# A vision tower on one core: attention tiled over the array's 32-row and 32-column groups

**Trace summary.** The page is one execution under the profiler, slowest core; times in us unless marked ns, Lnnn a source line. Parts: engine busy times, 40 slices in busy tenths (PEclk is TensorE's granted clock), DMA queues, the critical chain, the costliest instruction groups (busy, mean ns, idle before and its releaser), DMA issues.

```text
span 89.0 us, 1461 instructions
## 1 busy us (share of the span) xinstructions
PE 78.4 (88%) x516; PEld 60.9 (68%) x516; DVE 52.1 (59%) x144; ACT 44.2 (50%) x89; POOL 17.5 (20%) x22
## 2 busy tenths in 40 slices
PE   4999698979979799979899979699999999699970
PEld 3778367548748489856886958377676888378850
DVE  4947662338786728537814248972365888694710
ACT  0854769768647673574346464739644272400000
POOL 7811492002349910000000000000523000000000
PEclk9999999999999999999999999999999999999999
DMA  1999900160270000001100002000000000010001
GB/s 21 327 388 419 401 7 0 44 135 1 61 118 7 0 0 4 7 4 30 30 0 0 7 0 45 15 0 0 0 0 0 7 0 0 0 60 0 0 0 60
DMA packets 4330, 4.89 MB, mean 55 GB/s; under 512 B 1634, under 2 KB 3426, under 8 KB 4196
## 3 DMA queue, kind: packets, MB, share of 16 engines
q1 hardware_dynamic: 3892, 4.19, 15.4%
q10 hardware_dynamic: 432, 0.62, 2.3%
HBM read 3.48 MB, written 0.27 MB: 42 GB/s over the span
## 4 chain that ended last, share of the span: by engine, by line
PE 53%; DVE 17%; ACT 10%; DMA 8%; SPq 4%; issue 4%; ACTq 0%; DVEq 0%
PE PS L1153 14%; DMA qkv_c<-qkv_f 8%; PE PS L909 5%; PE PS L1026 5%; SPq L348 4%; PE PS L1107 4%; PE PS L1005 3%; ACT lnv L461 3%; ACT rstd L464 2%; DVE mx L691 2%; DVE prob L696 2%; PE PS L954 2%; PE PS L1141 2%; PE PS L927 2%; PE PS L963 2%
## 5 line engine op out<-in xcount | busy, mean ns | idle before, releaser
L1153 PE MATMUL PS<-hsc,weo_s 128*128 128x260 f32 x56 | 14.0, 382 | 0.0
L832 DVE TENSOR_TENSOR hsc<-hid,PS 128x520 f32<-128x520 f32 x14 | 9.4, 692 | 4.5 <-PE PS L1141 4.5
L1153 PEld LDWEIGHTS PS<-hsc,weo_s 128*128 128x128 f32 x56 | 9.9, 190 | 2.0
L909 PE MATMUL PS<-zeros 128*128 128x256 f32 (+1 forms) x30 | 9.8, 457 | 1.2 <-DVE zeros L601 1.2
L1026 PEld LDWEIGHTS PS<-v,probT 65*65 65x65 f32 x128 | 8.5, 139 | 3.0 <-ACT probT L522 2.6
L1026 PE MATMUL PS<-v,probT 65*65 65x17 f32 x128 | 8.7, 210 | 1.0 <-ACT probT L522 1.0
L691 DVE TENSOR_REDUCE mx<-PS 65x8 f32<-65x520 f32 x8 | 5.6, 696 | 6.4 <-PE PS L1005 6.4
L402 POOL TENSOR_TENSOR hsp<-hid,cb_s 128x520 f32<-128x520 f32 x2 | 2.6, 1284 | 33.5 <-ACT cb_s L565 33.5
L1005 PE MATMUL PS<-k_l,q_l 128*65 128x260 f32 x32 | 8.4, 383 | 0.0
L909 PEld LDWEIGHTS PS<-zeros 128*128 128x128 f32 x30 | 6.8, 237 | 2.3 <-DVE zeros L601 1.2
L1107 PE MATMUL PS<-flat,win_s 128*128 128x260 f32 x32 | 7.9, 385 | 0.0
(11 more groups left out here) (147 smaller groups left out, 136.8 us busy)
## 6 DMA issues: line engine op xcount, KB each, us to landing
weo_s<-weo SPq DMA_DIRECT2D x1, 1024.0 KB, 7.3
qkv_c<-qkv_f SPq DMA_DIRECT2D x8, 97.5 KB, 3.5
wtok_s<-wtok SPq DMA_DIRECT2D x2, 256.0 KB, 3.7
win_s<-win SPq DMA_DIRECT2D x1, 512.0 KB, 5.4
ctx_f<-ctx_c SPq DMA_DIRECT2D x8, 32.5 KB, 2.1
out<-o_s SPq DMA_DIRECT2D x2, 130.0 KB, 1.8
x_s<-patches ACTq DMA_DIRECT2D x1, 256.0 KB, 3.1
x_s<-patches SPq DMA_DIRECT2D x1, 256.0 KB, 4.7
```

What stands on the lines that cost most here:

```text
L832: nc.vector.tensor_tensor(hsc[:, n % 3], hid[:, h, NK:PAIRS], bank(cb_bank(e), HT).unsqueeze(1).to_broadcast([EMB, NK, HT]), ALU.mult).the ...
L909: mm(bank(b, n), zeros[:, 0:EMB], zeros[:, 0:n], start=True, stop=True)
L1153: last = mm(bank(y_bank(h), HT), weo_s[:, e, k], src[:, k], start=False, stop=(e == EXPERTS - 1 and k == NK - 1))
```

**Starting point.**

| what | value |
|---|---|
| time, median of 3 | 91.64 us |
| the profiled execution's own time / its span | 90.78 us / 89.0 us |
| PE (TensorE matmul) busy, instructions | 78.4 us (88%), 516 |
| PEld (TensorE weight load) busy | 60.9 us, 516 |
| DVE (VectorE) busy | 52.1 us (59%) |
| ACT (ScalarE) busy | 44.2 us (50%) |
| granted TensorE clock | 1.00 in every slice |
| normalised rows of half 0 ready / first scores start | 13.6 us / 22.5 us |
| half 0 ready for the experts (`flat`) | 52.4 us |
| residual products and output products, both halves, PE busy | 1.3 us + 1.2 us |
| product of the centred output weights, PE busy | 0.4 us |
| a logarithm / an exponential of 128 x 260 on ScalarE | 477 ns / 420 ns |
| the ten filler passes at the start | 4.3 us |

**Computes.**

```python
def reference(x, ...):                               # x: 8 images of 128 x 128
    p = unfold_patches(x)                            # (8, 64, 256), 16 x 16 patches
    g = p @ noisy(W1).T + noisy_b1
    h = (g * tanh(softplus(g)) * (p @ noisy(W2).T + noisy_b2)) @ W3.T + b3 + pos
    h = concat([cls_tok, h], 1)                      # (8, 65, 128)
    n = layernorm(h)
    Q, K, V = (n @ W.T + b for W, b in (q, k, v))    # each (8, 65, 128)
    Q, K, V = (t.reshape(8 * 8, 65, 16) for t in (Q, K, V))   # the rows of one image, cut in 8 groups
    c = (softmax(Q @ K.T / 4) @ V).reshape(8, 65, 128)
    h = h + layernorm(c @ Wo.T + bo + n) * gamma + beta
    flat = layernorm(layernorm(h)) * ln_scale + ln_bias
    shared = swiglu(flat @ shared_in.T) @ shared_out.T + shared_b
    # 8 experts in 2 groups: argmax of the group gate, top 2 of 4 by softmax, weights comb (520, 8)
    routed = cnt @ expert_bias + sum(comb[:, e:e+1] * (swiglu(flat @ expert_in.T) @ expert_out[e].T)
                                     for e in range(8))
    return h + shared + routed                       # all f32
```

**Modification.** Half 0's Q, K and V are no longer regrouped by transfers. For each chunk j and each image i one product takes the 16 weight columns of that chunk (padded with zeros to 32, in `wtile`, which GpSimd fills) against the 65 tokens of image i and writes to rows 32 i to 32 i + 31 of PSUM, that is, to one of four column tiles of the array: 32 products of 65 columns for each of Q, K and V. VectorE adds the bias and writes them in group order. Half 1 keeps the full products and the four transfers.

A unit is now two images of four groups, and its scores are eight products of 65 x 65, each on the 32 rows of its image (a row tile), without zero padding of K. The transposes stay. The contexts are computed once per two units, transposed: 16 products (65 x 32 weights of V, 65 columns) write each image's context to its 32 rows, and 16 more with a weight of ones write the denominators to the same rows of the next bank. ScalarE takes the reciprocal as a logarithm and an exponential of 128 x 260, and VectorE's normalising product writes the chunks directly to `ctx_c`. The output product runs from there: for each image eight products of 65 columns, one per chunk, with that chunk's output weights on the image's 32 rows (`cwo`, made by 32 products of 128 columns at the start), summed in PSUM; the residual is added on VectorE. The back transposes, their copies, the second set of transfers, ten of the fifteen filler products and the zeroing of K are gone. The order of the programs of TensorE, ScalarE and VectorE is new: both token nets of half 1's gate run earlier, the denominators go between the units, and units 6 and 7 and the output product of half 1 lie among the router and the experts of half 0.

```diff
+PART = GROUPS // 2
+UI = 2
+UNIT = UI * PART
+UNITS = GROUPS * HI // UNIT
...
-WARM_START = (1, 2)
-WARM_REGROUP = 1
-WARM_ROUTE = 2
-WARM_TAIL = 2
-WARM_UNIT = 128
...
+        def tile_bank(c):
+            return (2, 0, 5)[c]
+
+        def tiles(c, half, n=1):
+            b = tile_bank(c) + half
+            return PS[:, b:b + n, 0:HT].rearrange("p b (j t) -> p b j t", t=TOKENS)
+
...
+        def score_banks(n):
+            return 2 if n == ALL_UNITS - 1 else UI * ((n + 1) % 2)
         def scores(n):
-            b = UG * (n % 2)
-            return PS[0:TOKENS, b:b + UG, 0:HT].rearrange("p g (i k) -> p g i k", k=TOKENS)
-
...
+        def context_bank(m):
+            return 4 if m == ALL_UNITS // UI - 1 else 6
+
+        def context(m, rows=slice(0, EMB)):
+            return PS[rows, context_bank(m), 0:HT]
+
+        def denominator(m, rows=slice(0, EMB)):
+            return PS[rows, context_bank(m) + 1, 0:HT]
+
...
-            for h in range(HALVES):
-                sp.wait_ge(s_qk, 2 * (h + 1))
-                sp.wait_ge(s_v, h + 1)
-                sp.wait_ge(s_zero, h + 1)
-                for i in range(HI):
-                    sp.dma_start(qkv_c[32 * i:32 * i + DH, h].rearrange("d j c t -> d j (c t)"),
-                                 qkv_f[:, h, i].rearrange("p c t -> p (c t)")).then_inc(s_qkvc[h][i], 16)
-            for h in range(HALVES):
-                sp.wait_ge(s_ctxc, 2 * (h + 1))
-                for i in range(HI):
-                    sp.dma_start(ctx_f[:, h, i, :], ctx_c[32 * i:32 * i + DH, h]).then_inc(s_ctxf[h], 16)
+            sp.wait_ge(s_qkv, 2)
+            sp.wait_ge(s_vout, 1)
+            sp.wait_ge(s_zero, 1)
+            for i in range(HI):
+                sp.dma_start(qkv_c[32 * i:32 * i + DH].rearrange("d j c t -> d j (c t)"),
+                             qkv_f[:, i].rearrange("p c t -> p (c t)")).then_inc(s_qkvc[i], 16)
...
+            pool.wait_ge(s_wqkvo, 16)
+            pool.wait_ge(s_wtile, 1)
+            nc.gpsimd.tensor_copy(wtile[:, :, :, 0:DH],
+                                  wqkvo_s[:].rearrange("p c (d j) -> p c j d", j=CHUNKS)).then_inc(s_wtile, 1)
...
-            def values_in(h):
-                regrouped(pool, h)
-                nc.gpsimd.tensor_copy(v_l[:, h].rearrange("p t j -> p j t"), qkv_c[:, h, :, 2]).then_inc(s_lv, 1)
-
-            values_in(0)
-            pool.wait_ge(s_zk, 2)
-            pool.wait_ge(s_lv, 1)
-            for i in range(HI - 1):
-                if i >= 1:
-                    pool.wait_ge(s_lk1, i)
-                keys_of(pool, 1, i, nc.gpsimd.tensor_copy, s_lk1)
-            pool.wait_ge(s_lk1, HI - 1)
-            values_in(1)
-            pool.wait_ge(s_lv, 2)
-            keys_of(pool, 1, HI - 1, nc.gpsimd.tensor_copy, s_lk1)
+            regrouped(pool)
+            nc.gpsimd.tensor_copy(*chunk_rows(q_l, 0)).then_inc(s_lq1, 1)
+            nc.gpsimd.tensor_copy(*chunk_rows(k_l, 1)).then_inc(s_lk1, 1)
+            nc.gpsimd.tensor_copy(*chunk_rows(v_l, 2)).then_inc(s_lv, 1)
...
+            def output_weights(half):
+                act.wait_ge(s_cwo_mm, half + 1)
+                nc.scalar.copy(cwo[:, half * HI:(half + 1) * HI],
+                               PS[:, (1, 6)[half]].rearrange("p (j c) -> p j c", c=EMB)).then_inc(s_cwo, 1)
...
+            def unit_copy(n):
+                act.wait_ge(s_pT, n + 1)
+                if n >= 4:
+                    act.wait_ge(s_pv, n // UI - 1)
+                nc.scalar.copy(probT[:, n % 4].rearrange("p (i g) k -> p i g k", i=UI), probTs).then_inc(s_pTs, 1)
+
+            def denominators(m):
+                act.wait_ge(s_pv, m + 1)
+                nc.scalar.activation(lden[:], denominator(m), ACT.Ln).then_inc(s_lden, 1)
+                act.wait_ge(s_lden, m + 1)
+                if m >= 1:
+                    act.wait_ge(s_ctxn, m)
+                nc.scalar.activation(rden[:], lden[:], ACT.Exp, scale=-1.0).then_inc(s_rden, 1)
...
+            def tile_rows(c, tokens):
+                t, done = ((q_l, s_lq), (k_l, s_lk))[c]
+                n = tokens.stop - tokens.start
+                dve.wait_ge(s_tile_mm[c], 1)
+                nc.vector.tensor_tensor(
+                    t[:, 0, tokens].rearrange("p t (b j) -> p b j t", b=2), tiles(c, 0, 2)[:, :, :, tokens],
+                    cols_s[:, C_TILE + CHUNKS * c:C_TILE + CHUNKS * (c + 1)].rearrange("p (b j) -> p b j", b=2)
+                    .unsqueeze(3).to_broadcast([EMB, 2, HI, n]), ALU.add).then_inc(done, 1)
...
-            def context_norm(n):
-                h, u = n // UNITS, n % UNITS
-                dve.wait_ge(s_pv, n + 1)
-                nc.vector.reciprocal(rden[:, n % 2], pv[:, :, DH]).then_inc(s_rden, 1)
-                dve.wait_ge(s_rden, n + 1)
-                nc.vector.tensor_tensor(
-                    ctxn[:, h, UG * u:UG * u + UG, :, 0:DH],
-                    pv[:, :, 0:DH].rearrange("p (g i) d -> p g i d", g=UG),
-                    rden[:, n % 2].rearrange("p (g i) -> p g i", g=UG).unsqueeze(3)
-                    .to_broadcast([TOKENS, UG, HI, DH]), ALU.mult).then_inc(s_ctxn, 1)
+                nc.vector.tensor_tensor(prob[:, n % 3].rearrange("p (i g) k -> p i g k", i=UI), scores(n),
+                                        mx[:, n % 2].rearrange("p (i g) -> p i g", i=UI).unsqueeze(3)
+                                        .to_broadcast([TOKENS, UI, PART, TOKENS]), ALU.subtract).then_inc(s_sub, 1)
+
+            def context_norm(m):
+                h, part = m // 2, m % 2
+                t_mid, j_mid = PART * TOKENS // CHUNKS, PART * TOKENS % CHUNKS
+                if part == 0:
+                    edge, edge_j, whole, tokens = slice(t_mid * CHUNKS, HT), slice(0, j_mid), slice(0, t_mid * CHUNKS), slice(0, t_mid)
+                else:
+                    edge, edge_j, whole, tokens = (slice(0, CHUNKS - j_mid), slice(j_mid, CHUNKS), slice(CHUNKS - j_mid, HT),
+                                                   slice(t_mid + 1, TOKENS))
+                dve.wait_ge(s_rden, m + 1)
+                nc.vector.tensor_tensor(ctx_c[:, h, edge_j, t_mid], context(m)[:, edge], rden[:, edge], ALU.mult)
+                nc.vector.tensor_tensor(ctx_c[:, h, :, tokens].rearrange("p j t -> p t j"),
+                                        context(m)[:, whole].rearrange("p (t j) -> p t j", j=CHUNKS),
+                                        rden[:, whole].rearrange("p (t j) -> p t j", j=CHUNKS),
+                                        ALU.mult).then_inc(s_ctxn, 1)
+
+            def attended_sum(h):
+                dve.wait_ge(s_cen[1], h + 1)
+                dve.wait_ge(s_cwo, 3)
+                nc.vector.scalar_tensor_tensor(out=attended_rows_of(xc[:, 1, h], h), in0=attended(h), scalar=cbo[:],
+                                               in1=attended_rows_of(n1[:, h], h), op0=ALU.add, op1=ALU.add).then_inc(s_xc[1], 1)
...
+            def project(c):
+                pe.wait_ge(s_n1, 2)
+                if c == 2:
+                    pe.wait_ge(s_lv, 1)
+                mm(bank(qkv_bank(c), HT), wqkvo_s[:, c], n1[:, 1], start=True, stop=True).then_inc(s_qkv_mm, 1)
+
+            def project_tiles(c, half):
+                pe.wait_ge(s_n1, 1)
+                pe.wait_ge(s_wtile, 2)
+                if c == 2:
+                    pe.wait_ge(s_XB, 2)
+                    pe.wait_ge(s_cwo, 2 + half)
+                for j in range(HI):
+                    for i in range(HI):
+                        last = mm(tiles(c, half)[image_rows(i), 0, j], wtile[:, c, half * HI + j],
+                                  n1[:, 0, i * TOKENS:(i + 1) * TOKENS], start=True, stop=True)
+                if c == 2 or half == 1:
+                    last.then_inc(s_tile_mm[c], 1)
...
             centered_weights()
             center_positions(0)
             token_net(0, 0)
             token_net(0, 1)
+            token_net(1, 0)
             embed(0)
             tokens_out(0)
+            token_net(1, 1)
             token_var(0)
-            token_net(1, 0)
             center_positions(1)
-            pe.wait_ge(s_wqkvo, 16)
-            project(0)
-            token_net(1, 1)
-            keep_warm(WARM_START[0], 6)
             embed(1)
             tokens_out(1)
+
+            def output_tiles(half):
+                pe.wait_ge(s_wtile, 2)
+                if half == 1:
+                    pe.wait_ge(s_n1, 1)
+                for j in range(HI):
+                    for i in range(HI):
+                        last = mm(PS[image_rows(i), (1, 6)[half], j * EMB:(j + 1) * EMB], wtile[:, 3, half * HI + j], center,
+                                  start=True, stop=True)
+                if half == 0:
+                    pe.wait_ge(s_XB, 1)
+                    last = mm(PS[:, 4, 0:1], center, cols_s[:, C_BO:C_BO + 1], start=True, stop=True)
+                last.then_inc(s_cwo_mm, 1)
+
+            output_tiles(0)
+            project_tiles(0, 0)
+            project_tiles(0, 1)
```

(219 more changed lines are left out.)

305 lines of the change are left out of this document (116 added, 189 removed).

**Effect.** New time over old: 1.0497, so slower.

The changed kernel takes 100.03 us in the median of four executions (95.77 to 104.02), the kernel before beside it 91.66 us. Executions of both kernels differ in how long the granted clock was down, so the ratio is taken over the least disturbed ones of each: 1.0497, with a 95% interval of 1.0387 to 1.0606. That is 96.2 us (the mean of 95.77 and 96.61) against 91.6: the change makes the kernel 5% slower. The profiled execution took 95.77 us, with a span of 94.0 us.

A forecast was written before the change was run, and what follows sets the result against it. The tensor engine was taken as the bound from 30 to 52 us (busy 20.47 of 22). With work of 21.8 for 23.1 us and less waiting, 4 to 5 us were expected to be left: 86.9 us, range 82.5 to 91.5.

The forecast's parts named there:

- 4 to 5 us less waiting: Whole kernel: net gain expected from shorter waits at the start, before the output product and in the router's gaps.
- Work of the tensor engine nearly unchanged: Tensor engine: 23.1 us of products removed, 21.8 us of new passes added, besides 5.0 us of fillers removed.
- prices of 25 and 45 ns a pass: Tensor engine: 640 new passes at 25 ns, 16 us; 128 score passes on two row tiles at 45 ns, 5.8 us.
- The output product: Tensor engine, both halves: 128 passes at 25 ns each; the residual and output products removed were put at 2.5 us.
- The start: Half 0's path to first scores: without the regrouping transfer they come near 18.5 us instead of 22.5, 4 us earlier.
- Half 1's last attention units: Units 6 and 7, laid into the router's gaps: part of the gain in waiting, without a size of its own.
- The denominators' logarithm and exponential: ScalarE, between attention units: an extra 0.9 us per pair of units, mostly beside the tensor engine.
- The strongest way to the other side: Tensor engine: poor tile overlap, 768 passes at 45 ns take 34.6 us for 23.1 removed; about 96 us; slower 0.17.

**Why the prediction was wrong.**

The prediction was 86.9 us, from a tensor engine with unchanged work and 4 to 5 us less waiting. Measured were 96.2 us against 91.6, a ratio of 1.0497.

**The main cause is the granted clock.** The prediction took it at 1.00 throughout, as every row before had it, and had no term for its fall. In the changed kernel it fell to half at 32.5 us and stayed there 13.7 us, while the engine was busy nearly throughout. With six filler products in three of the engine's waits, which change nothing of the computation, the clock held there, and the same 200 passes from half 0's output product to half 0's readiness for the experts took 10.1 us in place of 14.0, of which 9.4 were at half clock; the ratio went from 1.0497 to 1.0009. The whole measured slowdown, some 4.5 us, is thus the price of the clock, and that is half of the distance of 9.3 us between forecast and result.

Three more numbers bear it out. None of ten executions of the change had a mean clock above 0.928; of 37 executions of the kernel before, 27 were at 0.98 or more. Two of those 37 were at 0.928, and their spans of 95.2 and 95.4 us (88.8 to 90.0 at 1.00) are as long as those of the change at that clock, 92.2 to 95.4. And a stall of 1.0 us, which the fillers also made go away, is not the loss: with only the wait in front of the first scores filled the stall was gone too, the clock fell all the same, and the ratio was 1.0506.

The Trainium skill ("TensorE: Matmul & The Clock Gate", "What's actually happening") states that the throttle is set by how busy the engine has been recently and has the two levels that the rows show. The traces agree as to the levels, and the falls at 32.5 to 33.3 us in both traces of the change and in the kernel with only the first wait filled lie inside a wait. The fall at 60.8 us in the kernel with six full fillers does not: there the engine had been busy without a break for 7 us.

**What exactly tips it is not settled.** Idle time of the tensor engine from 18 to 33 us, by the profiled executions, beside the mean clocks:

| kernel | idle in 15 us | executions at 0.98 or more |
|---|---|---|
| before | 1.8 | 27 of 37 |
| before, ten filler products out | 3.2 | 5 of 10 |
| change (two traces) | 3.9, 3.2 | 0 of 10 (best 0.928) |
| change, only the wait at 31.9 us filled | 2.7 | 0 of 4 (best 0.945) |
| change, only the wait at 18.5 us filled | 1.8 | 0 of 4 (best 0.909) |
| change, six full fillers | 0.7 | 4 of 10 |
| change, six fillers with 32 weight columns | 0.8 | 4 of 10 |
| change, six full fillers, half 1's output product on four row tiles | 0.6 | 2 of 4 |
| the same, last denominators inverted on VectorE | 0.7 | 0 of 4 (best 0.963) |

Within the change, less idle time in all goes with a higher clock only if the wait at 31.9 us is among what is filled. But the kernel before, without its ten fillers, was idle as long as the change and kept its clock at 1.00 through this stretch in its profiled execution. So idle time in all is not the whole. Whether it counts where the idle time lies, or what kind of passes lie between the waits, no run separated; that fillers with 32 weight columns did as well as full ones shows only that either filled the waits. The waits' share is not certain either: with all three filled, ten of the 20 executions with full or narrow fillers were still at 0.946 or below. That the ten fillers were taken out is not the cause by itself: the kernel before without them took 0.9961 of its time, though none of its ten executions was at 1.00, against 21 of 37.

**The rest: with the clock held better, most of the expected gain is still not there.** With six fillers, at a mean clock of 0.981, the change equals the kernel before, where 4 to 5 us were forecast. At that same mean clock it is ahead, with spans of 89.1 to 90.3 us (eight executions with full or narrow fillers) against 91.1 to 91.7 (four), though a mean does not say which work the fall met. The only executions of any changed kernel at 1.00 are two with the output product mended as told below, with 87.9 and 88.4 us against 88.8 to 90.0. So some 1 to 2 us of the 4 to 5 are there. The forecast had not added its 4 to 5 us up from terms; these are the steps behind it:

- *Work of the tensor engine nearly unchanged, 21.8 us of new passes for 23.1 us taken away: right, by luck of two errors.* No row and no run shows its prices of 25 and 45 ns a pass. Column-tile passes were put at 25 ns and take 15 ns in the projections (1.95 us for 128) and 14 ns in the contexts; score passes on two row tiles were put at 45 ns and take 39 to 43. The output product, also put at 25 ns, takes 31 ns with four row tiles alternating and 61 with two. By the pieces of the chains at full clock the new passes add up to about 20 us.
- *The output product was mis-sized.* For half 1 the 64 passes were put at 1.6 us and took 3.9 us, where the residual and the output product had taken 0.88 us. Its images alternated in pairs, in two PSUM banks. With all four images alternating in four banks the 64 passes took 2.05 us and the ratio to the kernel before went from 1.0009 to 0.9834. The Trainium skill ("TensorE: Matmul & The Clock Gate", "Packing small matmuls") has a weight load overlap the matmuls in flight when it goes to another row group, and tiles of differing groups run side by side; the halved cost with four groups in turn agrees.
- *The start was forecast 4 us earlier, and came 2.5 us earlier* (20.0 for 22.5 us). The projections were faster than forecast, but K's copy stood on VectorE behind half 1's normalisation: the tensor engine idled 1.5 us for it.
- *Half 1's last attention units, laid into the gaps of half 0's router, were to keep the gain; they moved it.* With the clock held up to there, half 0 was ready for the experts at 46.1 us, 6.3 us ahead of the kernel before. Half 1 was ready at 69.8, 1.2 us behind it (3.4 us at half clock lie in between), and the tail from there is 20.4 us in this trace, in the change's and in that of the kernel before. In the change itself 6.7 us were lost between the two milestones, all of it at full clock: 1.6 us more from half 0's readiness to the first broadcast (7.3 for 5.7 us), 2.4 us because half 1's output product now starts behind two experts and the bias product, 3.2 us for that product and the broadcast in its middle, and 0.6 us less behind it.
- *The denominators' logarithm and exponential were put "mostly beside the tensor engine".* For the last group the chain of the change runs through them (start us, us, what):

```profile
54.05 0.40 ACT lden L514
...
54.47 0.42 ACT rden L518
...
54.91 1.28 ACT L577
56.20 0.39 ACT sa L557
56.59 0.27 ACT routeT L566
...
57.46 0.44 DVE hid L844
```

  In this chain of the change the load of the silu table (L577, 1.28 us) starts only behind them, and behind it come the first gated product's silu and the router's weights. What this costs was only read there: the run that moved the inversion to VectorE put 1.77 us in the same path and took 1.0198 of the time of the kernel before, so it does not price it.

The strongest way to the other side was named as poorly overlapping tiles at 45 ns a pass and 96 us. The measured 96.2 us match it by luck: the projections and contexts overlap well at 14 to 15 ns, and only the passes on two alternating row tiles come near 45 ns or above.

**What to carry to other kernels.**

Give the granted clock a term of its own before work is split into short tiled passes, and judge the change over several executions with the clock of each: here 13.7 us at half clock made up the whole slowdown, and only ten executions, all at 0.928 or below, told it from the falls that the kernel before has in some of its own. Look then at what the tensor engine waits for between the passes. Six filler products in three waits brought the clock to 0.981 in 8 of 20 executions; in one of the waits alone they brought little or nothing. Read each kind of tiled pass from the trace by how many tiles alternate: on row tiles the same 64 passes took 3.9 us in pairs and 2.05 us in fours. And follow both halves of a pipelined kernel to the milestone that the tail hangs on: 6.3 us gained on half 0 are worth nothing if half 1's chain is queued behind half 0's work.

**What was not expected of the hardware.**

- Two-pass f32 products on four column tiles run at 15 ns a pass (128 passes of 65 columns in 1.95 us), weight loads included. The Trainium skill ("TensorE: Matmul & The Clock Gate", "Wait — 56ns, not 53.3ns?") gives about 25 ns as the least distance between starts; the measurement is below it and decides.
- The engine stood still for 1.0 us in the middle of a context group, seven passes before its end, with no semaphore to wait for. It came at the same pass in three traces (twice the change, once with only the wait at 31.9 us filled) and not in the five kernels with fillers in front of the first scores, which put three products, six passes, ahead of it. What it waits for, no run shows.
- VectorE's reciprocal of 128x260 from PSUM takes 1.77 us, where a product of the same size takes 0.43.
- The clock of an unchanged kernel varies this much on one core: 37 executions of the kernel before had mean clocks from 0.85 to 1.00 and spans from 88.8 to 102.4 us.
